# Last pass of a graph network: one chunk per block, gelu in PSUM, the sum on VectorE, Newton once for four blocks

**Profile.** One profiled execution on the slowest core, in us unless ns is written; L12 is line 12 of the kernel. 1 busy time (PEld: TensorE's weight loads), 2 busy tenths in 40 slices (PEclk: granted clock), 3 DMA queues, 4 the chain that ended last, 5 costly groups with the idle time before them and its releaser, 6 DMA issues.

```text
span 4665.3 us, 83094 instructions
## 1 busy us (share of the span) xinstructions
PE 3246.0 (70%) x16856; PEld 2727.6 (58%) x16856; DVE 3066.1 (66%) x7983; ACT 1640.8 (35%) x4220; POOL 3295.6 (71%) x2459
## 2 busy tenths in 40 slices
PE   2666666677777777777756666666599999945554
PEld 1334433456666666666656666666499889834444
DVE  3444444456676666676657666666488888869999
ACT  0111111133444444444423222222234434346666
POOL 3777777757888877878778888888657777732222
PEclk9999999998999888998967667666567777755665
DMA  7555555556666666666658777777567777634443
GB/s 289 125 125 125 125 122 122 126 104 125 129 132 126 131 124 123 126 134 122 130 141 236 216 211 220 217 211 217 143 149 164 170 163 164 148 119 142 144 142 127
DMA packets 1056101, 712.35 MB, mean 153 GB/s; under 512 B 776489, under 2 KB 852238, under 8 KB 1056034
## 3 DMA queue, kind: packets, MB, share of 16 engines
q1 hardware_dynamic: 863926, 595.44, 43.2%
q0 software_dynamic: 185024, 90.27, 17.3%
q10 hardware_dynamic: 7084, 25.91, 1.4%
HBM read 408.55 MB, written 302.67 MB: 152 GB/s over the span
## 4 chain that ended last, share of the span: by engine, by line
POOL 34%; issue 22%; PE 18%; DMA 13%; DVE 8%; ACT 2%; another core or an unknown queue 1%; POOLq 1%; SPq 0%; DVEq 0%; ACTq 0%
POOL rows L568 17%; POOL sums L603 13%; DMA sums<-summed,s_rows 6%; PE pG L696 5%; DMA rows<-sums,g_rows 4%; POOL sums L611 4%; PE pT L678 3%; DMA rows<-x,g_rows 3%; DVE nt_b L1088 2%; PE pG L703 2%; PE pG L695 1%; PE pEM L722 1%; DVE rinv_i L1090 1%; DVE nt_a L1086 1%
## 5 line engine op out<-in xcount | busy, mean ns | idle before, releaser
L603 POOL DMA_INDIRECT sums<-summed,s_rows x784 | 1334.5, 1702 | 437.9 <-issue 228.5
L568 POOL DMA_INDIRECT rows<-sums,g_rows x980 | 1094.7, 1117 | 329.9 <-issue 272.7
L678 PE MATMUL pT<-ident,rows 128*128 128x128 f32 x3136 | 681.3, 335 | 593.1 <-DMA rows<-sums,g_rows 244.5
L678 PEld LDWEIGHTS pT<-ident,rows 128*128 128x128 f32 x3136 | 483.7, 183 | 671.4 <-DMA rows<-sums,g_rows 277.9
L851 ACT COPY xt<-pT 128x256 f32<-128x256 f32 (+1 forms) x1078 | 499.0, 463 | 580.2 <-PE pT L678 566.3
L696 PE MATMUL pG<-w_gru,xt 128*128 128x256 f32 x2352 | 661.7, 406 | 0.0
L1037 DVE TENSOR_TENSOR same<-keyr,keyc 128x512 f32<-128x512 int32 (+1 forms) x392 | 216.2, 551 | 514.7 <-PE pD L767 488.2
L696 PEld LDWEIGHTS pG<-w_gru,xt 128*128 128x128 f32 x2352 | 486.3, 207 | 106.0 <-issue 10.9
L703 PE MATMUL pG<-w_u,xt 128*128 128x64 f32 (+1 forms) x2744 | 532.0, 347 | 0.0
L703 PEld LDWEIGHTS pG<-w_u,xt 128*128 128x128 f32 x2744 | 504.3, 266 | 13.6
L701 PE MATMUL pG<-bias,ones 65*128 65x256 bf16 (+1 forms) x784 | 278.1, 355 | 335.2 <-ACT xt L851 309.5
(11 more groups left out here) (110 smaller groups left out, 6496.5 us busy)
## 6 DMA issues: line engine op xcount, KB each, us to landing
x_nodes<-xn SPq DMA_DIRECT2D x294, 256.0 KB
rows<-x_nodes SPq DMA_DIRECT2D x294, 256.0 KB
keyr<-key_rows SPq DMA_DIRECT2D x196, 256.0 KB
sums<-zeros SPq DMA_DIRECT2D x98, 512.0 KB, 3.6
rows<-sums SPq DMA_DIRECT2D x196, 256.0 KB
rows<-sums SPq DMA_DIRECT2D x98, 512.0 KB
sums<-zeros SPq DMA_DIRECT2D x98, 260.0 KB, 2.8
rows<-sums SPq DMA_DIRECT2D x98, 260.0 KB
```

What stands on the lines that cost most here:

```text
L568: pool.indirect_dma_start(to[:, 0, :], None, src, bass.IndirectOffsetOnAxis(g_rows[b.q][:, col:col + 1], 0)).then_inc(gathered.sem(b), 16)
L603: pool.indirect_dma_start(dst, bass.IndirectOffsetOnAxis(s_rows[b.q][:, col:col + 1], 0), summed[b.q][:, at:at + n], None, compute_op=ALU. ...
L678: t = pe.transpose(pT[:, c, i * P:(i + 1) * P], rows[b.q][:, at:at + P], ident[:, :])
```

**Starting point.**

| | us |
|---|---|
| median of 3 runs (lowest to highest) | 4647.44 (4639.88 to 4659.14) |
| the profiled execution, time / span | 4667.03 / 4665.3 |
| first and last start of GpSimd's add of the last pass | 4126.6, 4649.9 |

**Task.**

```python
# fourth layer: messages are summed per target node into agg, then
h = (1.0 + eps) * node_features + agg
out = jax.nn.gelu(h @ W_upd + b_upd)          # tanh approximation
# outside of the layer:
x = _layernorm(x + out)     # (x - m) / sqrt(v + 1e-5) over the 64 features, in float32
```

**Patch.** Only the last pass is changed.

- A block is one chunk of 8 groups: four transposes into one PSUM buffer, one copy, one bias product and four products of 128 columns, one gelu.
- The gelu is written back to PSUM in place. VectorE instead of GpSimd adds x, into a ring of eight tiles `y4`; GpSimd has no work left in this pass.
- Newton's rsqrt runs once for four blocks, on 32 values per partition, in two halves of six operations put between VectorE's other work.
- TensorE runs the update of block s and then the transposes of block s+1.
- ScalarE's order in a step becomes square of s-1, gelu of s+1, four scalings of s-7, copy of s+2, the other four scalings of s-7. The store comes 11 steps after the load (6 before).

The diff, without the changes of the class `Pair` and of `steps`, which let the loop be unrolled by 8 instead of 4, and without the declarations of the tiles and of the wider bias:

```diff
-CHUNKS = {1: 3, 2: 3, 3: 3, 4: 2}
+CHUNK = {1: CH, 2: CH, 3: CH, 4: NG}
+CHUNKS = {1: 3, 2: 3, 3: 3, 4: 1}
+BATCH4 = 4
+RING4 = 2 * BATCH4
+SCALE_SKEW4 = 7
-STORE_SKEW = {1: 8, 2: 6, 3: 8, 4: 6}
+STORE_SKEW = {1: 8, 2: 6, 3: 8, 4: 11}
...
+        y4 = sb("y4", [P, RING4, NG * D])
...
             pool.wait_ge(dst_added, 32 * PAIRS * 4)
 
-            def gelu_plus_x(b):
-                pool.wait_ge(g_used.sem, g_used.at(4, b, 1))
-                pool.wait_ge(in_rows.sem(b), in_rows.at(4, b))
-                if (b - SLOTS).real:
-                    pool.wait_ge(ln_done.sem, ln_done.at(4, b - SLOTS))
-                pool.tensor_tensor(y[b.q][:, 0:NG * D], act_n[b.p][:, 0:NG * D], rows[b.q][:, 0:NG * D], ALU.add
-                                   ).then_inc(y_done.sem, 1)
-
-            steps(pool, gelu_plus_x, 0)
-
 
         @block.tensor
         def _(pe):
...
 
             def transpose_chunk(ph, b, k):
 
-                last = min(updated[ph], (k + 1) * CH)
+                last = min(updated[ph], (k + 1) * CHUNK[ph])
                 if k == 0:
                     pe.wait_ge(in_rows.sem(b), in_rows.at(ph, b))
                     if ph > 2:
...
                     pe.wait_ge(t_copied.sem, t_copied.at(ph, b, k - 2))
                 per = 1 if ph in (1, 3) else 2
                 a = W if ph == 4 else 0
-                for i, g in enumerate(range(k * CH, last, per)):
+                for i, g in enumerate(range(k * CHUNK[ph], last, per)):
                     at = a + g * P // per
                     t = pe.transpose(pT[:, c, i * P:(i + 1) * P], rows[b.q][:, at:at + P], ident[:, :])
                 t.then_inc(t_done.sem, 1)
...
                 c, g0 = buf(ph, b, k), bank(ph, b, k)
                 ring = 2 if ph == 1 else 4
                 if b.reg is not None or CHUNKS[ph] * b.c + k >= ring:
-                    used = y_done if ph == 3 else g_used
+                    used = y_done if ph > 2 else g_used
                     pe.wait_ge(used.sem, used.at(ph, b, k - ring))
-                n = min(updated[ph], (k + 1) * CH) - k * CH
+                n = min(updated[ph], (k + 1) * CHUNK[ph]) - k * CHUNK[ph]
                 x = xt[c]
                 if ph == 1:
                     for g in range(n):
...
             def body4(s):
                 if first(s):
                     transpose_chunk(4, s, 0)
-                    transpose_chunk(4, s, 1)
                 update_chunk(4, s, 0)
                 if (s + 1).real:
                     transpose_chunk(4, s + 1, 0)
-                update_chunk(4, s, 1)
-                if (s + 1).real:
-                    transpose_chunk(4, s + 1, 1)
 
             steps(pe, body4, 0, ahead=2)
 
...
                 c = buf(ph, b, k)
                 if b.reg is not None or CHUNKS[ph] * b.c + k >= 2:
                     act.wait_ge(g_done.sem, g_done.at(ph, b, k - 2))
-                n = min(updated[ph], (k + 1) * CH) - k * CH
+                n = min(updated[ph], (k + 1) * CHUNK[ph]) - k * CHUNK[ph]
                 n = n * P if ph in (1, 3) else n * D
                 act.copy(xt[c][:, 0:n], pT[:, c, 0:n]).then_inc(t_copied.sem, 1)
 
...
                 n = updated[ph] * D
                 act.activation(sq[b.p][:, 0:n], y[b.q][:, 0:n], ACT.Square).then_inc(sq_done.sem, 1)
 
-            def scale(b):
-
-                may_scale(act, 4, b)
-                rinv = rinv_i[b.q // 2][:, b.p, :].bitcast(F32)
-                for g in range(NG):
-                    i = act.activation(groups(xn[b.q], g, 1)[:, 0, :], groups(y[b.q], g, 1)[:, 0, :], ACT.Copy,
+            def gelu(b):
+
+                act.wait_ge(g_done.sem, g_done.at(4, b))
+                g = pG[:, bank(4, b, 0), :]
+                act.activation(g, g, ACT.Gelu_apprx_tanh).then_inc(gelu_done.sem, 1)
+
+            def square4(b):
+                act.wait_ge(cen_done.sem, cen_done.at(4, b))
+                if (b - 2).real:
+                    act.wait_ge(ssq_done.sem, ssq_done.at(4, b - 2))
+                act.activation(sq[b.p][:, 0:NG * D], y4[:, b.o, :], ACT.Square).then_inc(sq_done.sem, 1)
+
+            def scale4(b, half):
+
+                if half == 0:
+                    act.wait_ge(newton.sem, newton.at(4, b - b.q, NEWTON - 1))
+                    if (b - SLOTS).real:
+                        act.wait_ge(st_x.sem(b), st_x.at(4, b - SLOTS))
+                rinv = rinv4[:, b.o // BATCH4, b.q * NG:(b.q + 1) * NG].bitcast(F32)
+                for g in range(half * NG // 2, (half + 1) * NG // 2):
+                    i = act.activation(groups(xn[b.q], g, 1)[:, 0, :], y4[:, b.o, g * D:(g + 1) * D], ACT.Copy,
                                        scale=rinv[:, g:g + 1])
-                i.then_inc(ln_done.sem, 1)
+                if half == 1:
+                    i.then_inc(ln_done.sem, 1)
 
             def copy_edges(ph, b):
                 act.wait_ge(e_trans.sem, e_trans.at(ph, b))
...
             def body4(s):
                 if first(s):
                     copy_chunk(4, s, 0)
-                    copy_chunk(4, s, 1)
-                for k in range(2):
-                    if s.real:
-                        act.wait_ge(g_done.sem, g_done.at(4, s, k))
-                        if (s - 2).real:
-                            act.wait_ge(y_done.sem, y_done.at(4, s - 2))
-                        act.activation(act_n[s.p][:, k * CH * D:(k + 1) * CH * D], pG[:, bank(4, s, k), 0:CH * D],
-                                       ACT.Gelu_apprx_tanh).then_inc(g_used.sem, 1)
-                    if (s + 1).real:
-                        copy_chunk(4, s + 1, k)
+                    copy_chunk(4, s + 1, 0)
+                    gelu(s)
                 if (s - 1).real:
-                    square(4, s - 1)
-                if (s - 3).real:
-                    scale(s - 3)
-
-            steps(act, body4, 3, ahead=2)
+                    square4(s - 1)
+                if (s + 1).real:
+                    gelu(s + 1)
+                if (s - SCALE_SKEW4).real:
+                    scale4(s - SCALE_SKEW4, 0)
+                if (s + 2).real:
+                    copy_chunk(4, s + 2, 0)
+                if (s - SCALE_SKEW4).real:
+                    scale4(s - SCALE_SKEW4, 1)
+
+            steps(act, body4, SCALE_SKEW4, ahead=3, unroll=RING4)
 
 
         @block.vector
...
             for t in (w_gru, w_self, w_nb, w_u3, bias, bias_hh, bias3):
                 dve.memset(t[:, :], 0.0)
             dve.memset(eps_col[:, :], EPS)
+            dve.memset(ssq4[:, :, :], 1.0)
             dve.memset(ones65[:, :], 1.0).then_inc(ready, 1)
             dve.wait_ge(pool_ready, 5)
             dve.tensor_copy(spare[:, :], spare_i[:, :])
...
                 dve.scalar_tensor_tensor(r[:, W:W + NG * D], r[:, 0:NG * D], eps1p[:, 0:1],
                                          r[:, RAW:RAW + NG * D], ALU.mult, ALU.add).then_inc(pre_done.sem, 1)
 
+            def gelu_plus_x(b):
+                dve.wait_ge(gelu_done.sem, gelu_done.at(4, b))
+                if (b - RING4).real:
+                    dve.wait_ge(ln_done.sem, ln_done.at(4, b - RING4))
+                dve.tensor_tensor(y4[:, b.o, :], pG[:, bank(4, b, 0), :], rows[b.q][:, 0:NG * D], ALU.add
+                                  ).then_inc(y_done.sem, 1)
+
+            def square_sums4(b):
+                dve.wait_ge(sq_done.sem, sq_done.at(4, b))
+                dve.tensor_reduce(ssq4[:, b.o // BATCH4, b.q * NG:(b.q + 1) * NG], groups(sq[b.p], 0, NG), AX_X, ALU.add
+                                  ).then_inc(ssq_done.sem, 1)
+
+            def row_sums4(b):
+                dve.wait_ge(y_done.sem, y_done.at(4, b))
+                dve.tensor_reduce(tot[:, 0:NG], groups(y4[:, b.o, :], 0, NG), AX_X, ALU.add).then_inc(sum_done.sem, 1)
+
+            def center4(b):
+                dve.wait_ge(sum_done.sem, sum_done.at(4, b))
+                v = groups(y4[:, b.o, :], 0, NG)
+                dve.scalar_tensor_tensor(v, spread(tot, NG), -1.0 / D, v, ALU.mult, ALU.add).then_inc(cen_done.sem, 1)
+
+            def newton4(b, k):
+
+
+                last = b + (BATCH4 - 1)
+                if not last.real:
+                    last = Pair(PAIRS - 1)
+                if k == 0:
+                    dve.wait_ge(ssq_done.sem, ssq_done.at(4, last))
+                else:
+                    dve.wait_ge(newton.sem, newton.at(4, b, k - 1))
+                if k == 2 and (b - RING4).real:
+                    dve.wait_ge(ln_done.sem, ln_done.at(4, b - (RING4 - BATCH4 + 1)))
+                r_i = rinv4[:, b.o // BATCH4, :]
+                r = r_i.bitcast(F32)
+                if k == 0:
+                    i = dve.tensor_scalar(var4[:, :], ssq4[:, b.o // BATCH4, :], 1.0 / D, EPS, ALU.mult, ALU.add)
+                elif k == 1:
+                    i = dve.tensor_scalar(seed4[:, :], var4[:, :].bitcast(I32), 1, None, ALU.logical_shift_right)
+                elif k == 2:
```

(88 more changed lines are left out.)

**Predicted.** With VectorE relieved, the copy-update-gelu-scalings chain at a mostly low clock was to set 4.6 us per block. Saving 0.88 us times 98, 86 us, less about 5 for the drain, gave 4566 us, range 4510 to 4615.

**Outcome.** Faster: a run takes 3.3% less time than it did.

The kernel takes 4493.35 us (median of four runs, 4485.0 to 4515.19), against 4651.92 us of the kernel before: ratio 0.9669, 95% interval 0.9628 to 0.971, some 158 us less. The profiled executions differ by 182 us, but 26.5 us of that lie ahead of the last pass, where nothing was changed: VectorE's first operation of the pass starts at 4121.3 us before and at 4094.8 us after. From there to the end of the span the pass took 544.0 us before (4665.3 - 4121.3) and takes 388.5 us now. Ratios in the experiments are to the kernel before as it ran beside each of them (median 4641.41 us beside the first four, 4664.41 us beside the last, which ran on another chip).

A forecast was written before the change was run, and what follows sets the result against it.

The forecast's parts named there:

- VectorE as the limit, and stretched by GpSimd: Last pass: VectorE 93.84% busy, 5.48 us per block; without GpSimd's add, stretched nt_b (379 ns) and centering (890 ns) shrink.
- VectorE's block: Last pass, after the change: five wide operations of about 0.69 us plus Newton, less the overlap, about 3.9 us.
- The new chain: Last pass, copy to copy through ScalarE and TensorE: 4.8 us at the low clock, below ScalarE's 3.8 at the high.
- the two paces: Last pass, per block: 4.8 us from the chain at the low clock, about 3.8 from ScalarE's work at the high.
- the forecast's mix: Last pass: granted clock 0.60, mostly low, so 4.6 us per block was taken.
- The longer drain: End of the last pass: scalings seven blocks behind give back about 5 us of the 86 us saved.
- The way to the other side, late rows: Last pass: loads queue on SyncE behind waiting stores; late rows hold VectorE, 5.6 us per block, about 4664 us; slower 0.04.

The follow-up runs named there:

- the first four: Against the kernel after: Newton for every block, 4599.72 us; add on GpSimd again, 4508.07; both, 4650.17; all eight scalings in one piece, 4609.48.
- the last, which ran on another chip: Three unused TensorE bias products per block added to the kernel after the change: 4471.98 us, ratio 0.96 to the kernel before.

**Why the prediction was right in direction and too small in size.**

- **Main cause of the outcome.** VectorE paced the last pass at 5.48 us per block, and 12 small Newton operations per block were its largest piece. Run once for four blocks, they let the pace fall to 3.73 us in the mean, where the forecast had 4.6. The pass is counted from VectorE's first operation in it to the end: 544.0 us before, 388.5 after. With Newton for every block put back alone, the kernel took 4599.72 us instead of 4493.35 (0.9919 of the time before, run beside it, instead of 0.9669), its pass 108 us longer at 4.88 us per block. With GpSimd's add put back alone the kernel took 4508.07 us, its pass 27 us longer. With both put back it took 4650.17 us, 1.0006 of the time before (0.9972 to 1.004): without these two parts nothing is left of the gain of some 158 us. Newton alone gives back 108 of it, the add alone 27, and the other 23 are lost only when both are back.
- **VectorE as the limit, and stretched by GpSimd: right.** The Newton step nt_b (minus half of r squared, times the variance) took 379 ns before and takes 182 on four times the values; with Newton per block it takes 160 ns without GpSimd's add beside it and 527 with it. The Trainium skill, in "SBUF — State Buffer", section "SBUF: two separate sides", tells of a shared pair of SBUF ports that a GpSimd operation, or a VectorE operation in a two-port mode or with two inputs in SBUF, locks for its whole duration, the other being fully blocked. The traces agree: with the add back on GpSimd, a VectorE operation on 32 values lasted 1.18 us and ended 0.04 us behind the add. VectorE's block was forecast at 3.9 us; that was too high, as it fits within 3.46 us, with VectorE 99% busy at that pace in the run with unused products told of below.
- **The new chain: right at the low clock.** The forecast was that copy, update, gelu and half of the scalings would set the pace at TensorE's low clock, and that at the high one this chain would be below ScalarE's work. At the low clock a block took 4.49 us, with ScalarE waiting 0.99 us for the update. At the high one it took 3.46 us without a visible gap on ScalarE, but the chain was not below: gelu still started 0.04 us behind TensorE's last product, and the chain's parts sum to the same 3.46 us (0.69 + 1.33 + 0.49 + 0.95). With all eight scalings between gelu and copy, the work unchanged, a block took 4.42 us at the high clock and 5.45 at the low, and the kernel 4609.48 us. Putting half of the scalings behind the copy gives no gain while VectorE is the limit, but without it nearly three quarters of the gain are lost (114.5 us of the pass's 155.5; the granted clock was lower in that run too, 0.66).
- **First miss: the sizes of the two paces.** 4.8 us at the low clock were 4.49, and 3.8 us at the high one were 3.46. From copy to copy the parts were 0.7 + 2.55 + 0.6 + 1.0, or 4.85, in the forecast and 0.69 + 2.36 + 0.49 + 0.95 in the trace. Whole durations were added up where neighbours overlap: ScalarE's gelu is recorded with 0.58 us but the next operation starts 0.49 us after it, the square 0.62 and 0.58, the copy 0.57 and 0.47. The Trainium skill, in "ScalarE: Activation LUTs", section "What ACT_TABLE_LOAD costs", gives such an overlap of about 93 ns between ScalarE operations back to back; the 0.09 us behind gelu and 0.10 behind the copy agree, and behind the square, where gelu follows TensorE's last product, it is 0.04. The update was put at 2.55 us and took 2.36: its eight products lasted 1.92 us, less than twice the 1.06 of four, and they began 0.41 us after the first load, as with the small chunk (0.43), so that the wider bias added nothing. With the forecast's mix of about four low blocks in five (4.6 lies there between 4.8 and 3.8), the measured sizes make 0.8 x 4.49 + 0.2 x 3.46 = 4.28 us, 31 us less over 98 blocks.
- **Second miss, the larger one: the clock was carried over.** The forecast took 4.6 us per block because the granted clock before was mostly low. It was 0.59 in the mean from 4130 to 4640 us before and was taken to stay there; after the change it is 0.82 from 4100 to 4460 us, and 29 of 98 updates ran at the low clock. That makes 3.76 us per block instead of 4.28, 51 us more. Both together are 82 us, and 4566 - 82 = 4484 us lies near the measured 4493; the 9 us between are not accounted for. That the clock answers to TensorE's own work was shown: with three unused products per block in its idle time the granted clock went to 1.00 and the kernel to 4471.98 us, its pass 28 us shorter, where 98 x (3.73 - 3.46) = 26 us was expected. In "TensorE: Matmul & The Clock Gate", Part 1, section "What's actually happening", the Trainium skill says that a monitor sets the clock by how busy TensorE has been recently; this run agrees.
- **The longer drain: right.** About 5 us were forecast. From the start of the last square to the end of the span it was 10.0 us (4655.29 to 4665.3) and is 16.6 now (4466.68 to 4483.3), 6.6 us more.
- **The way to the other side, late rows: did not come.** In the pass after, TensorE waited for VectorE's prepared rows 1.9 us in all from 4150 to 4400 us, while the DMA engines moved 205 to 220 GB/s instead of 144.

Not settled: TensorE's order (update before the next transposes) and the chunk of 8 were not undone alone; they are shown only to bring nothing while VectorE is the limit. That the clock before the change was low for the same reason, TensorE's idle time, was not tested: no unused products were added to that kernel. What set which blocks of the kernel after ran at the low clock is not shown either.

**What to carry to other kernels.**

When the full engine is relieved, the next pace is not the next-busiest engine's share but the larger of its start-to-start work and the longest loop through several engines; add that loop from starts, not durations, and put work that nobody waits for (here half of the scalings) behind the operation on which the loop depends. Small operations of fixed cost are best run once for several blocks: here 12 of them per block cost a fifth of the pass, and one of them takes 160 ns on 8 values and 182 on 32. A granted clock read before a change need not hold after it (0.59 and 0.82 here) and must not be carried into the sum; give the sum at both levels, and if TensorE has idle time, a few unused products can be cheaper than the low clock (28 us of the pass here).

**What the runs showed of the hardware.**

TensorE's busy share alone did not tell its clock. In the kernel after the change it was busy 57 to 58% of the time at a mean granted clock of 0.81 to 0.91; with Newton put back for every block it was busy 69 to 70% of the time, in records that are longer at the low clock, and the granted clock stayed at 0.50 from 4200 to 4500 us. With three unused products added it was busy 71 to 72% at 1.00. In the kernel after the change the low clock mostly came for three blocks in a row, between runs of four to eight blocks (once 23) at the high one.

VectorE's stall beside GpSimd did not meet every operation: in the run with the add on GpSimd a row sum of squares that ran beside the add took its usual 0.69 us, while operations on 32 values and the sum (1 + eps) x + sums were held, the latter at 1.78 us instead of 0.75.
